# The front of stage D moved to the end of stage C, decay products on GpSimd, and sums in halves

## The edit

The transpose, the projections, the split and the bias of D's values run in C's generator and in C's one PSUM bank. `q_stack`, `k_stack` and `v_aug` exist twice, by the parity of the batch; room for them comes from `keep`, `x1`, half of `score` and the shared space of C. D's own generator begins with the scores. GpSimd multiplies the decays in C for all batches but the last, and ScalarE makes the first decay. In B, GpSimd signals each quarter of a product, VectorE sums a product in two halves, and the order has a step for each. The orders of all engines are new; `PE_ORDER` has 611 letters `F`. The orders, the semaphores and repeated edits are left out below.

```diff
 DEEP = 3
-CHAINED = {"a": 5, "b": 22, "c": 8, "d": 7}
+PIECES = 4
+PARTED = 2
+CHAINED = {"a": 5, "b": 26, "c": 7, "d": 7}
...
-    "AFFAAASASAAAAAAFFFAAFFFAAFFFAAFFFAAFFFAAFFFAFFAFAFFFAFFAFAFFFAFFAFAFFFAFAFFFFAFFFFFFFFFFFFFFFFFFFAFF"
...
+    "AFFAAASASAAAAAAFFAAFFAAFFAAFFAAFFAAFFAFAFAFFAFAFAFFAFAFAFFAFAFFAFFFFFFFFFFFFAFFAAAFFFFFFFFFFFFFFFFFF"
...
-        x1 = tile4("x1")
+        x1 = delta
...
-        score = sb("score", [P, NT, NH1, NH1])
+        score = sb("score", [P, 2, NH1, NH1])
...
-        qk_raw, qk_rest = space_d[:, 0:2, :], space_d[:, 2:4, :]
+        qk_raw, qk_rest = space_c[:, 4:6, :], space_c[:, 6:8, :]
         qk_part = sb("qk_part", [P, 2, PARTS, T], BF16)
-        q_stack = sb("q_stack", [P, NH2, T], BF16)
-        k_stack = sb("k_stack", [P, NH2, T], BF16)
-        v_aug = sb("v_aug", [P, NT, NH2, SLOT])
+        q_stacks = sb("q_stack", [P, 2, NH2, T], BF16)
+        k_stacks = sb("k_stack", [P, 2, NH2, T], BF16)
+        v_augs = sb("v_aug", [P, 2, NT, NH2, SLOT])
         neg_max = sb("neg_max", [P, NT, NH2])
...
+        def decay_keys(engine, n):
+
+            flat_q = g_q.rearrange("p c n -> p (c n)")
+            flat_k = g_kT.rearrange("p c n -> p (c n)")
+            if n == 0:
+                return engine.tensor_tensor(flat_q, g_qT.rearrange("p c n -> p (c n)"), decay[0][:, :], ALU.mult)
+            m = 1 << (n - 1)
+            blocks = pairs(decay[n - 1][:, :], 1)
+            many = T // (2 * m)
+            engine.tensor_tensor(pairs(flat_q, m)[:, :, 1, :], pairs(flat_q, m)[:, :, 1, :],
+                                 blocks[:, :, 0, :].broadcast_to([P, many, m]), ALU.mult)
+            engine.tensor_tensor(pairs(flat_k, m)[:, :, 0, :], pairs(flat_k, m)[:, :, 0, :],
+                                 blocks[:, :, 1, :].broadcast_to([P, many, m]), ALU.mult)
+            return engine.tensor_tensor(decay[n][:, :], blocks[:, :, 0, 0], blocks[:, :, 1, 0], ALU.mult)
+
+        def decays_on_pool(b):
+            return b < B - 1
+
...
                 sp.wait_ge(spilled.sem, spilled.at(b))
-                for i, (to, parts) in enumerate(((q_stack, Q_PARTS), (k_stack, K_PARTS))):
+                if b >= 2:
+                    sp.wait_ge(sT_ps.sem, sT_ps.at(b - 1, 0))
+                for i, (to, parts) in enumerate(((q_stacks[:, b % 2], Q_PARTS), (k_stacks[:, b % 2], K_PARTS))):
...
                     for h in range(0, NH1, NH1 // 4):
                         some = slice(h, h + NH1 // 4)
-                        last = gp.tensor_tensor(prod_qk(j)[:, some], q[:, some], k[:, some], ALU.mult)
-                    last.then_inc(qk_done.sem, 1)
+                        gp.tensor_tensor(prod_qk(j)[:, some], q[:, some], k[:, some], ALU.mult).then_inc(qk_done.sem, 1)
+                        if h % (NH1 // PIECES) == NH1 // PIECES - NH1 // 4 and h < NH1 - NH1 // 4:
+                            yield
...
+                if decays_on_pool(b):
+                    pool.wait_ge(gq_done.sem, gq_done.at(b))
+                    decay_keys(gp, 0).then_inc(decayed.sem, 1)
+                    yield
+                    for n in range(1, LEVELS + 1):
+                        pool.wait_ge(ga_ps.sem, ga_ps.at(b, n + 1))
+                        pool.wait_ge(decayed.sem, decayed.at(b, n))
+                        decay_keys(gp, n).then_inc(decayed.sem, 1)
+                        yield
...
-            def stream_d(b):
-
+                yield
                 for i in (0, 1):
                     pool.wait_ge(hqk_done.sem, hqk_done.at(b, i + 1))
                     gp.tensor_tensor(qk_rest[:, i, :], qk_raw[:, i, :], qk_part[:, i, 0, :], ALU.subtract
                                      ).then_inc(qk_less1.sem, 1)
                     yield
...
+                act.wait_ge(gth_done.sem, gth_done.at(b))
+                fire(decay[0][:, :], g_th, ACT.Copy, scale=0.5, bias=0.5).then_inc(decay0_done.sem, 1)
...
-                    dve.wait_ge(qk_done.sem, qk_done.at(b, j + 1))
-                    ve.tensor_reduce(score[:, j], prod_qk(j), AX.X, ALU.add).then_inc(dve_b.sem, dve_b.inc())
+                    for part in range(PARTED):
+                        some = slice(part * NH1 // PARTED, (part + 1) * NH1 // PARTED)
+                        dve.wait_ge(qk_done.sem, qk_done.at(b, 4 * j + (part + 1) * 4 // PARTED))
+                        ve.tensor_reduce(score[:, j % 2, some], prod_qk(j)[:, some], AX.X, ALU.add
+                                         ).then_inc(dve_b.sem, dve_b.inc())
+                        yield
...
-                    dve.wait_ge(pv_done.sem, pv_done.at(b, j + 1))
-                    ve.tensor_reduce(attn_tok[:, j], prod_pv(j), AX.X, ALU.add).then_inc(pv_used.sem, 1)
+                    for part in range(PARTED):
+                        some = slice(part * NH1 // PARTED, (part + 1) * NH1 // PARTED)
+                        dve.wait_ge(pv_done.sem, pv_done.at(b, 4 * j + (part + 1) * 4 // PARTED))
+                        last = ve.tensor_reduce(attn_tok[:, j, some], prod_pv(j)[:, some], AX.X, ALU.add)
+                        if part < PARTED - 1:
+                            yield
...
-                ve.tensor_scalar(decay[0][:, :], g_th, 0.5, 0.5, ALU.mult, ALU.add).then_inc(dve_c.sem, dve_c.inc())
...
+                if not decays_on_pool(b):
+                    dve.wait_ge(gq_done.sem, gq_done.at(b))
+                    decay_keys(ve, 0).then_inc(decayed.sem, 1)
...
-                    if n:
...
+                    if n and not decays_on_pool(b):
+                        decay_keys(ve, n).then_inc(decayed.sem, 1)
...
-                    pe.wait_ge(ln_mv[2].sem, ln_mv[2].at(b, 0))
+                    pe.wait_ge(hv_done.sem, hv_done.at(b, 0))
...
                 last.then_inc(gow_ps.sem, 1)
-
-            def stream_d(b):
+                yield
+
                 pe.wait_ge(xn_done.sem, xn_done.at(b))
-                if later(b):
-                    pe.wait_ge(ln_mv[5].sem, ln_mv[5].at(b, 0))
-                turn(bank4(psD, 0), xn).then_inc(xnT_ps.sem, 1)
+                turn(bank4(psC, 0), xn).then_inc(xnT_ps.sem, 1)
                 yield
                 pe.wait_ge(xnT_done.sem, xnT_done.at(b))
-
                 for i, wT in enumerate((qwT, kwT)):
+                    if i:
+                        pe.wait_ge(hqk_done.sem, hqk_done.at(b, 1))
                     for e in range(NT):
                         m = D >> e
-                        last = mm(bank4(psD, 1 + i)[:, e, :], wT[0:m, :], tile_of(xnT[0:m, :], e))
+                        last = mm(bank4(psC, 0)[:, e, :], wT[0:m, :], tile_of(xnT[0:m, :], e))
                     last.then_inc(hqk_ps.sem, 1)
+                    yield
+                pe.wait_ge(hqk_done.sem, hqk_done.at(b))
                 for e in range(NT):
                     m = D >> e
-                    last = mm(bank4(psD, 0)[:, e, :], tile_of(xnT[0:m, :], e), vwT[0:m, :])
+                    last = mm(bank4(psC, 0)[:, e, :], tile_of(xnT[0:m, :], e), vwT[0:m, :])
                 last.then_inc(hv_ps.sem, 1)
-                yield
+
+            def stream_d(b):
+                if later(b):
+                    pe.wait_ge(ln_mv[5].sem, ln_mv[5].at(b, 0))
                 pe.wait_ge(stacked.sem, stacked.at(b))
-                pe.wait_ge(hqk_done.sem, hqk_done.at(b))
                 pe.wait_ge(hv_done.sem, hv_done.at(b))
+                q_stack, k_stack, v_aug = q_stacks[:, b % 2], k_stacks[:, b % 2], v_augs[:, b % 2]
                 for n in range(NH2 * NT):
                     h, j = n // NT, n % NT
```

More of the change, by code:

```diff
@@ new lines @@
+    "AFFAAASASAAAAAAFFAAFFAAFFAAFFAAFFAAFFAFAFAFFAFAFAFFAFAFAFFAFAFFAFFFFFFFFFFFFAFFAAAFFFFFFFFFFFFFFFFFF"
+    "FFFFFFAFFBABBABABAAAAAAAFFAAFFAAFFAAFFAAFFAAFFFBAFFBAFFAFFAFAFAFFABAFABABABABBFBBFBABFFAACCACFFCFFCF"
+    "FCFFFCFFFFACABCABACBBABACACAAACAFFAAFFAAFFCACAFCACAFFAAFFAFFFFAFFFFFFFAFFFFFFFFFFAFAFABAFBFFCFFFFCFA"
+    "FAFCFAFBFFCFABABFFFBFBBABABBABAFDDDFFFFCDDFDCDDFDCDDDFDFDCDDFDADCDDADDDCDDADDBDADDBDCDBCBDDDBCDDDDDC"
+    "DDDDCAADDCDDADDCDDDDADDDDCADDCDDADDDDCDDADDCDADDADADADFAAFFAAFFACBAFFACFABACFAFFAFACFAFBAFABABABABBF"
@@ new lines @@
+    "BBFBABFFAACDDDCADDDCFFCDDFDCDDFDFDFDDFDFDFDADFDBDADDDCDDADDBDADDDBCBBCDDDCDDDACADDADDCDDADDADDCDDADD"
+    "DDCDDDDADDCDDCADDDDCDDADDCDADDADFFADADAAFFAAFFFAFAFABCAFFCFABACFAFFAFACFAFABFABBFFFFBBABABBABBADDDFF"
+    "DFDFDDFDFDCDFDCDDDFCFFCDDDCDDDFCDDFDFDFDADFDBDADDDCDABACBDDDBDDCDDDBCDDAADDCDDACDDDDADDDDCDDDDADDCDD"
+    "CADDDDCDDADDCDADDADADDAFFAAFFFFAAFFAACFFBAFCFABACFAFFAFACFAFBAFABABABABBFBBFBABFFAACDDDCADDDCFFCDDFD"
+    "CDDFDFDFDDFCDDADFDBDACDDDADBCDDDABDCDDDDCAABCABCDDDADDCDDDADDACDDACDDADDDDCDDADDCDADDDDDDDADFFFFADDD"
@@ new lines @@
+    "DDDDADDFADCADCFADCDAFBCFABAFFAFFAFFFFAFAFFAFFBAFABABABABBFBBFBDDDABFFADDDADDDCDCADDDCFFCDDFDCDDFDFDF"
+    "DFCDDFDACDDACDDDADBCDADBCBAABCABDDCDDDADDDACDDADDCDADCDADDDCDDADDCDADDDADDFADDADFDDADDDDDADDFADACAFF"
```

(135 more changed lines are left out.)

87 lines of the change are left out of this document (31 added, 56 removed).

## What the kernel has to compute

```python
# A: delta rule over time, then a gated MLP
S = S + b_t * (v_t - S k_t) k_t^T;  o_t = S q_t;  x = x + o @ Wo;  x = x + (silu(h2 @ w_gate) * (h2 @ w_up)) @ w_down
# B: attention among the 16 heads of one token, then 8 experts mixed by a softmax gate
att = softmax(einsum('bthd,btgd->bthg', q, k) / sqrt(8));  out = einsum('bthg,btgd->bthd', att, v)
x = x + (out @ Wo + bo);  x = x + einsum('btd,edf,bte->btf', h2, We, gate)
# C: gated linear attention
state = g_t[:, None] * state + k_t v_t^T;  out_t = q_t state;  y = layernorm(x + out @ Wo + bo) * gamma + beta
# D: softmax attention over 512 tokens, 8 heads of 16, on a layernorm of y
attn = softmax(q k^T * 128**-0.5);  out = (attn v) @ o_w + o_b
```

## Baseline

| | before |
|---|---|
| median of three runs | 1197.26 us (1195.39 to 1198.11) |
| the profiled execution | 1197.42 us, span 1195.7 us |
| TensorE matmuls busy | 1071.5 us (90%) |
| VectorE busy | 812.7 us (68%) |
| ScalarE busy | 531.7 us (44%) |
| GpSimd busy | 593.6 us (50%) |
| `F` letters in `PE_ORDER` | 1027 |

### Its profile

The page is one execution under the profiler, slowest core; times in us unless marked ns, Lnnn a source line. Parts: engine busy times, 40 slices in busy tenths (PEclk is TensorE's granted clock), DMA queues, the critical chain, the costliest instruction groups (busy, mean ns, idle before and its releaser), DMA issues.

```text
span 1195.7 us, 19735 instructions
## 1 busy us (share of the span) xinstructions
PE 1071.5 (90%) x7343; PEld 849.4 (71%) x7343; DVE 812.7 (68%) x1831; ACT 531.7 (44%) x1386; POOL 593.6 (50%) x669
## 2 busy tenths in 40 slices
PE   2788588889989998999899989998989999999997
PEld 1686486678666966686667766876668778877874
DVE  2313865885998499948896798769885986663151
ACT  2114125215456454645365356444754266056134
POOL 9003934674359433955386457533875457111200
PEclk9699799899999899989999989999999999999999
DMA  4000000003100140004000500040004000400400
GB/s 92 7 3 8 1 1 10 1 1 69 21 1 1 47 52 1 1 23 75 1 1 23 76 1 1 10 89 1 2 1 89 1 1 10 81 1 1 89 1 10
DMA packets 32337, 27.01 MB, mean 23 GB/s; under 512 B 5041, under 2 KB 30193, under 8 KB 32241
## 3 DMA queue, kind: packets, MB, share of 16 engines
q1 hardware_dynamic: 32240, 25.75, 11.8%
HBM read 17.35 MB, written 8.39 MB: 22 GB/s over the span
## 4 chain that ended last, share of the span: by engine, by line
PE 67%; DVE 15%; POOL 5%; ACT 4%; issue 4%; SPq 2%; DMA 2%; DVEq 0%; ACTq 0%; POOLq 0%
PE psA L1293 31%; PE psD L1293 17%; PE psC L1293 9%; PE psB L1293 6%; POOL prod L619 2%; DVE neg_max L1253 2%; DVE score L1101 1%; DVE space_a L1015 1%; SPq L493 1%; PE psD L1298 1%; DVE acc L1167 1%; PE psA L1298 1%; DVE space_c L1203 1%; ACT xsA L704 1%; PE psB L1298 1%
## 5 line engine op out<-in xcount | busy, mean ns | idle before, releaser
L1293 PE MATMUL psA<-ident 128*128 128x128 f32 x2054 | 295.6, 279 | 0.0
L1293 PEld LDWEIGHTS psA<-ident 128*128 128x128 f32 x2054 | 278.9, 195 | 18.3 <-issue 5.4
L619 POOL TENSOR_TENSOR prod<-qkv 128x512 f32<-128x512 f32 x128 | 165.6, 1328 | 47.2 <-DVE qkv L1094 40.8
L629 POOL TENSOR_TENSOR prod<-score,qkv 128x512 f32<-128x512 f32 x128 | 162.9, 1309 | 37.5 <-ACT score L704 37.4
L1253 DVE TENSOR_REDUCE neg_max<-psD 128x1 f32<-128x512 f32 x256 | 158.3, 682 | 20.4 <-PE psD L1293 19.8
L704 ACT ACTIVATE space_d<-psD 128x512 f32<-128x512 f32 x256 | 140.7, 595 | 57.9 <-PE psD L1293 57.1
L566 POOL TENSOR_TENSOR var_eps<-mv,eps_ln 128x4 f32<-128x4 f32 x32 | 6.7, 210 | 254.7 <-DVE mv L1004 254.7
L1293 PE MATMUL psC<-space_c 128*128 128x128 f32 x608 | 90.8, 289 | 19.7 <-DVE g_attnT L1015 19.0
L1293 PE MATMUL psA<-space_a 128*128 128x128 f32 x576 | 82.3, 293 | 25.0 <-DVE space_a L1015 21.9
L1293 PEld LDWEIGHTS psC<-space_c 128*128 128x128 f32 x608 | 79.3, 198 | 34.9 <-DVE decay L1205 25.6
L1293 PEld LDWEIGHTS psA<-space_a 128*128 128x128 f32 x576 | 75.2, 203 | 36.2 <-issue 15.1
(11 more groups left out here) (269 smaller groups left out, 2075.7 us busy)
## 6 DMA issues: line engine op xcount, KB each, us to landing
parts<-qk_part SPq DMA_DIRECT2D x16, 384.0 KB, 2.3
q_stack<-parts SPq DMA_DIRECT2D x48, 128.0 KB, 4.1
k_stack<-parts SPq DMA_DIRECT2D x48, 128.0 KB, 7.0
x_in<-in_L_attn_x SPq DMA_DIRECT2D x8, 256.0 KB, 7.1
out<-y SPq DMA_DIRECT2D x8, 256.0 KB, 2.3
experts<-in_L_ffn_We SPq DMA_DIRECT2D x1, 512.0 KB, 7.9
w_L_attn_Wq<-in_L_attn_Wq SPq DMA_DIRECT2D x2, 64.0 KB, 2.4
w_L_attn_Wk<-in_L_attn_Wk SPq DMA_DIRECT2D x2, 64.0 KB, 2.2
```

The lines of the kernel that those rows point to most:

```text
L619: last = gp.tensor_tensor(prod_qk(j)[:, some], q[:, some], k[:, some], ALU.mult)
L629: last = gp.tensor_tensor(prod_pv(j)[:, some], p[:, some], v[:, some], ALU.mult)
L1293: return pe.matmul(out, lhsT, rhs, start=start, stop=stop)
```

## Measured

Faster: a run takes 4.5% less time than it did.

The kernel after takes 1143.28 us (median of four runs, 1140.8 to 1146.24), the kernel before 1197.12 us beside it: a ratio of 0.9553, 95% interval 0.9527 to 0.9578. The profiled execution has a span of 1141.8 us, 53.9 us shorter.

A forecast was written before the change was run, and what follows sets the result against it. The prediction took TensorE's nearly always busy fixed order and D's loop as the limits. It took 6 us a batch over seven batches, 42 us, not summed from its terms, giving 1155 us, range 1115 to 1188.

The forecast's parts named there:

- What bounds the kernel: Steady stretch: TensorE's nearly always busy fixed order meets D's loop, which runs batch behind batch, front included, every 118.7 us.
- The front out of D's loop: D's front: a second stack lets it run beside the batch before; alone, D could go at about 95 us.
- The decays: C's levels: two products a level move to GpSimd, 0.65 us each instead of 0.42; a level grows half a microsecond.
- The halved sums: VectorE sums start while GpSimd still multiplies: about a microsecond for each of 16 or so exposed sums.
- 6 us a batch over seven batches: Whole kernel: the net gain taken for the change, 42 us in all, giving 1155 us.
- Idle matmuls that only thin a wait that stays: TensorE's order: 416 fewer idle matmuls, many of which only thin a wait that stays; no size given.
- The way to the other side: GpSimd: decays and B's products queue behind each other, C's chain grows over 8 us a batch, 1215 us; slower 0.11.

## Looking back

### Why the prediction was right in direction and size, and where it was wrong

Forecast were 1155 us, measured 1143.28 us, within the range. The main cause of the gain, as far as undoing the parts shows it, is that seven batches' decay products left VectorE's full in-order queue. With the decays alone put back the kernel took 1204.01 us, 60.7 us more; with orders remade by one rule for all engines they cost 39.1 us, again the most of the three parts. With about as much useless VectorE work added in their place, while GpSimd kept the decays, it took 1209.72 us. The other two parts are needed as well: whole sums cost 30.2 us (13.9 with remade orders), and the front back in D's loop 23.7 us with remade orders. These costs add up to more than the 53.8 us gained, as the changed kernel's orders were made for all three parts together; they are no shares of the gain.

- **What bounds the kernel.** The prediction named TensorE's fixed order and D's loop, in which the front of a batch waits for the end of the batch before. D did run batch behind batch before, but this step failed for the change: with the front taken out of the loop and the decays back on VectorE a batch still took 118.8 us from front to front, as before, and in the changed kernel D's banks wait for the front in the first batches. The engine it left out was VectorE, in one fixed order for B's sums, C's copies and D's maxima, so that work for one stage delays the others. Busy shares alone don't decide it (from 300 to 900 us VectorE 81.5% before and 79.8% after, TensorE without its idle matmuls 78.7% and 81.8%); the work added to VectorE does speak for it. Whether as much useful work added to TensorE would cost as much was not tested.
- **The front out of D's loop, taken as the source of the gain in every batch but the last.** By the prediction D could then go at about 95 us instead of 118.7, held back by the other chains, and the last batch's front would stay in series. The latter failed, and of the former little came. From the first batch to the seventh D's last sums follow each other every 116.0 us instead of 117.6; the last step fell from 86.6 to 63.2 us, as the last front ran 20.5 us ahead of the end of the batch before. With the orders of all engines remade by one rule, putting the front back cost 23.7 us (21.2 between the two profiled executions' last sums, 18.4 of them in that last step). The front alone, without the other two parts, took 1225.08 us in the changed kernel's orders, so its own share in the 53.8 us isn't settled by these runs.
- **The decays, counted as a cost to be set against the gain.** The estimate of 0.65 us for a product on GpSimd was right (medians 0.661 and 0.642 us). It counted two products a level, where there are three. The sign of the term was wrong: it looked at one level's length and not at the VectorE time that came free. By the sum of their durations the decay products took 84.3 us of VectorE before and 8.1 us after; its busy time fell by 46.5 us in all. Put back, the decays show in the pace: D's last sums of the first to the seventh batch then follow each other every 123.8 us instead of 116.0, longer than the 117.6 of the kernel before.
- **The halved sums, about a microsecond for each of some 16 exposed sums, mostly in the first and the last batch.** The mechanism was right for the first batch: whole sums brought the first front 9.9 us later. In the last step from front to front they cost next to nothing (87.5 us against 87.2), and in the six between 15.8 us, which the term left out. The size stays open between 13.9 us, with remade orders, and 30.2 us, where some whole sums also stood later in VectorE's order than the second halves had.
- **6 us a batch over seven batches.** Fronts came 118.7 - 111.1 = 7.6 us closer, 53.2 us in all, but D's last sums until the seventh batch only 1.6 us. The gain shows in the first batch, whose last sum came 20.9 us earlier, and in the last, 23.5 us. The number was near by luck, as the 6 us weren't worked out from the terms, and a front that gives less was made up by decays that give more.
- **Idle matmuls that only thin a wait that stays.** Right: thinned alone, 1027 to 611, the kernel before took 1199.34 us.
- **The way to the other side, a queue on GpSimd that makes C's chain over 8 us longer.** It didn't come: GpSimd's busy time rose from 593.6 to 684.2 us, yet its idle time ahead of B's first products fell from 47.2 to 7.4 us, since VectorE fed it sooner. From the first decay to the end of C's normalised output it took 75.5 us a batch, the mean of the first seven, against 73.7 before.

The runs leave open what new orders alone would have done for the kernel before. That orders matter as much as the parts is shown: the changed kernel with the same parts in orders remade by another rule took 1200.99 us, with VectorE busy 770.5 us, nearly the same as 766.2. Less work on VectorE is thus not enough without an order that uses it. TensorE's clock went the same way as the time (57 us at 1.2 GHz in the changed kernel, 126 us with the decays back on VectorE, summed from the trace's record of the granted clock), but it doesn't seem to be the cause: with the idle matmuls thinned the kernel before had 120 us at 1.2 GHz instead of 88 us, and its time grew by 2 us.

### What to carry to other kernels

Where several stages share an engine with a fixed order, count the work per batch on each engine over the steady stretch, not only the loop of one stage: here 68.4 and 76.0 us more on an engine that was busy some 80% of it cost 60.7 and 66.4 us. That is a price in these orders and no law: the halved sums give the same engine 5.4 us more work, and without them the kernel was 30.2 us slower. Moving work to a slower engine paid here, where the slower engine had waited for the fast one. To tell occupancy from a longer chain, add useless work of the same size that no other engine waits for. And compare the two kernels at an event that the change leaves in its place, here D's last sum and not the front.

### What the runs showed of the hardware that was not expected

VectorE's products of two SBUF operands wait for GpSimd's. The tile view of decay, with the decays back on VectorE:

```profile
L441 DVE TENSOR_TENSOR space_c<-space_c,decay x56: 398/424/1506, 206.9 to 1086.4; 128x256 f32<-128x256 f32 x56
L443 DVE TENSOR_TENSOR space_c<-space_c,decay x56: 410/419/1512, 207.2 to 1086.7; 128x256 f32<-128x256 f32 x56
```

The median is 0.42 us, but some take 1.5 us. Of the 56 of the second line, 17 took over 1 us; of the 56 in the kernel before, 6 did (counted in the traces). All 17 ran beside a GpSimd instruction and ended 0.28 or 0.29 us after it; of the 39 that took under 0.5 us, 36 ran beside none. The timeline of the run with added products, VectorE and GpSimd:

```profile
473.45 2.58 POOL L644 TENSOR_TENSOR prod<-qkv 128x512 f32<-128x512 f32 x2
473.63 2.81 DVE L1235 TENSOR_TENSOR scratch<-join,joinT 128x176 f32<-128x176 f32 x3
```

Three small products, estimated at about 0.85 us together (the shortest of them took 0.28 us), take 2.81 us and end just after two of GpSimd's. The page "SBUF — State Buffer" of the Trainium skill, section "Who interferes with whom", says: "A DVE instruction with two SBUF inputs contends with a GpSimd instruction that reads SBUF". The traces agree, with 0.42 us alone and up to 1.51 us beside GpSimd. So a two-operand product moved off VectorE frees more of it than its median duration says.
